# Third layer's cross-attention: rows of each head selected before the division

### Which function is being tuned?

```python
def _L2_xattn_ref(query, key, value, mask, Wq, bq, Wk, bk, Wv, bv, Wo, bo):
    B, T, H, NH = (4, 512, 256, 16)
    DK = H // NH
    ...
    scores = jnp.einsum('bhqd,bhkd->bhqk', q, k) / jnp.sqrt(jnp.asarray(DK, q.dtype))
    scores = jnp.where(mask[:, None, None, :], jnp.asarray(-1000000000.0, scores.dtype), scores)
    p_attn = jax.nn.softmax(scores, axis=-1)
    ctx = jnp.einsum('bhqk,bhkd->bhqd', p_attn, v)
    ctx = ctx.transpose(0, 2, 1, 3).reshape(query.shape[0], -1, NH * DK)
    return ctx @ Wo.T + bo
```

### What was edited?

The rows of the even head are selected from both halves of bank 6 (sums, then mixes), then those of the odd head are added to them; what is left is 128 columns of sums and 128 columns of mixes. The reciprocal is taken of these 128 sums, and a multiply of 128 columns writes `OT2`. Bank 6 now comes free at the end of the second combination; before, it came free at the end of the multiply by the reciprocal. `c.go` issues an instruction that signals the end of it, `c.settle` waits for all those issued so far, and `c.do` is both. `RECS2E`, `MIXED2` and `PART2` become two buffers of sums and mixes for each step.

```diff
--- before.py
+++ after.py
@@ -2246,7 +2246,7 @@
     work.at = at
     GATED_T = [work(512) for _ in range(4)]
     work.at = end_of_turned
-    RECS2E, MIXED2, PART2, OT2 = work(256), work(2, 2, SEQ), work(2, SEQ), [work(DC, P), work(DC, P)]
+    PARTS2, MIXED2, OT2 = [work(2, SEQ), work(2, SEQ)], [work(2, SEQ), work(2, SEQ)], [work(DC, P), work(DC, P)]
     LEAST2, HEAD_OF, SQUARES = [work(2) for _ in range(6)], work(2), work(TILES)
 
     def tiles_of(g):
@@ -2311,15 +2311,21 @@
         def divide(q):
             t, blk = q // 2, q % 2
             dve.wait_ge(S("l2x mixed"), q + 1)
-            c.do(nc.vector.reciprocal(RECS2E, bank(6)[:, 256:512]))
-            nc.vector.tensor_tensor(MIXED2.rearrange("p b s q -> p (b s q)"), bank(6)[:, 0:256], RECS2E, ALU.mult)\
-                .then_inc(S("l2x divided"), 1)
-            dve.wait_ge(S("l2x divided"), q + 1)
-            c.do(nc.vector.tensor_scalar(PART2, MIXED2[:, :, 0, :], HEAD_OF[:, 0:1], None, ALU.mult))
+            both = [bank(6)[:, 256 * n:256 * n + 256].rearrange("p (b s q) -> p b s q", b=2, s=2) for n in range(2)]
+            if q:
+                dve.wait_ge(S("l2x oT"), q)
+            for n in (1, 0):
+                c.go(nc.vector.tensor_scalar(PARTS2[n], both[n][:, :, 0, :], HEAD_OF[:, 0:1], None, ALU.mult))
+            c.settle()
+            for n in (1, 0):
+                nc.vector.scalar_tensor_tensor(MIXED2[n], both[n][:, :, 1, :], HEAD_OF[:, 1:2], PARTS2[n], ALU.mult, ALU.add)\
+                    .then_inc(S("l2x divided"), 1)
+            dve.wait_ge(S("l2x divided"), 2 * q + 2)
+            c.do(nc.vector.reciprocal(PARTS2[1], MIXED2[1]))
             if t >= 2:
                 dve.wait_ge(S("l2x y"), t - 1)
-            nc.vector.scalar_tensor_tensor(OT2[t % 2][:, blk, :].rearrange("p (b q) -> p b q", q=SEQ), MIXED2[:, :, 1, :],
-                                           HEAD_OF[:, 1:2], PART2, ALU.mult, ALU.add).then_inc(S("l2x oT"), 1)
+            nc.vector.tensor_tensor(OT2[t % 2][:, blk, :].rearrange("p (b q) -> p b q", q=SEQ), MIXED2[0], PARTS2[1], ALU.mult)\
+                .then_inc(S("l2x oT"), 1)
 
         def residual(t):
             dve.wait_ge(S("l2x y"), t + 1)
@@ -2531,7 +2537,7 @@
                                                     PT2[(4 * q + n) % 8][:, (2 * b + k) * P:(2 * b + k + 1) * P],
                                                     start=(k == 0), stop=(k == 1))
             last.then_inc(S("l2x mixed"), 1)
-            banks.until(6, S("l2x divided"), q + 1)
+            banks.until(6, S("l2x divided"), 2 * q + 2)
 
         def project(t):
             pe.wait_ge(S("l2x oT"), 2 * t + 2)
```

### Where does the old version spend its time?

One profiled execution on the slowest core, in us unless ns is written; L12 is line 12 of the kernel. 1 busy time (PEld: TensorE's weight loads), 2 busy tenths in 40 slices (PEclk: granted clock), 3 DMA queues, 4 the chain that ended last, 5 costly groups with the idle time before them and its releaser, 6 DMA issues. The chain is left out here.

```text
span 1913.9 us, 23488 instructions
## 1 busy us (share of the span) xinstructions
PE 1428.0 (75%) x8677; PEld 1022.8 (53%) x8678; DVE 752.0 (39%) x2558; ACT 540.8 (28%) x1176; POOL 265.3 (14%) x270
## 2 busy tenths in 40 slices
PE   6999998419994489315987999828999936629993
PEld 3567766317773255204665666527887713417772
DVE  7662456640103464895366641120111136720102
ACT  2223764102120235125354531102222112102120
POOL 0001443040003106100322100030000032030003
PEclk9999999759997689756999999959999967859996
DMA  5120000254441310000000000034555330014432
GB/s 220 45 105 6 13 18 1 100 206 146 129 146 58 71 32 1 1 0 34 12 23 23 13 1 0 1 118 150 183 183 177 128 132 1 35 63 145 132 133 77
DMA packets 59651, 146.52 MB, mean 77 GB/s; under 512 B 16181, under 2 KB 40786, under 8 KB 50834
## 3 DMA queue, kind: packets, MB, share of 16 engines
q1 hardware_dynamic: 54930, 132.43, 20.3%
q0 software_dynamic: 4608, 12.59, 2.1%
HBM read 124.09 MB, written 20.89 MB: 76 GB/s over the span
## 5 line engine op out<-in xcount | busy, mean ns | idle before, releaser
L347 PE MATMUL PS<-work 128*128 128x256 f32 (+4 forms) x2312 | 534.4, 391 | 13.7 <-PEq L272 10.9
L347 PEld LDWEIGHTS PS<-work 128*128 128x128 f32 (+2 forms) x2312 | 419.7, 184 | 118.1 <-issue 27.6
L1553 ACT ACTIVATE work<-PS,work 128x256 f32<-128x256 f32 (+2 forms) x248 | 121.8, 491 | 374.1 <-PE PS L347 374.1
L347 PE MATMUL PS<-XNT_all,params 128*128 128x512 f32 (+2 forms) x432 | 175.5, 553 | 7.3 <-DVE work L764 2.4
L1571 DVE TENSOR_TENSOR work<-PS,work 128x256 f32<-128x256 f32 (+2 forms) x78 | 33.0, 423 | 255.0 <-PE PS L347 255.0
L347 PE MATMUL PS<-params,work 128*128 128x256 f32 (+1 forms) x488 | 107.0, 367 | 31.9 <-DVE X L1808 19.6
L1588 POOL DMA_INDIRECT work<-slots_out,work x48 | 45.6, 951 | 611.1 <-SPq L1584 426.4
L1561 DVE COPY work<-PS 128x256 f32<-128x256 f32 (+2 forms) x56 | 22.3, 440 | 253.4 <-PE PS L1285 253.4
L347 PEld LDWEIGHTS PS<-XNT_all,params 128*128 128x128 f32 (+1 forms) x432 | 70.6, 184 | 78.3 <-issue 66.5
L347 PEld LDWEIGHTS PS<-params,work 128*128 128x128 f32 x488 | 82.5, 195 | 49.4 <-issue 34.1
L1285 PE MATMUL PS<-constants,work 128*128 128x128 f32 x156 | 25.3, 285 | 103.2 <-DMA work<-slots_in 103.0
(11 more groups left out here) (369 smaller groups left out, 2087.8 us busy)
## 6 DMA issues: line engine op xcount, KB each, us to landing
work<-l2f_experts SPq DMA_DIRECT2D x28, 1024.0 KB, 5.2
work<-l0f_experts SPq DMA_DIRECT2D x14, 1024.0 KB, 5.3
work<-l3f_experts SPq DMA_DIRECT2D x14, 1024.0 KB, 5.3
slots_out<-work SPq DMA_DIRECT2D x68, 128.0 KB
work<-ctxT SPq DMA_DIRECT2D x16, 512.0 KB, 8.4
work<-slots_in SPq DMA_DIRECT2D x62, 128.0 KB, 2.1
params<-params_e SPq DMA_DIRECT2D x1, 4354.0 KB, 31.6
XN_all<-ctx SPq DMA_DIRECT2D x8, 512.0 KB, 3.4
```

Source lines behind the costliest of these rows:

```text
L347: last = nc.tensor.matmul(out_, lhsT(i), rhs(i), start=(first and i == 0), stop=(last_ and i == n - 1))
L1553: nc.scalar.activation(HT[n % 2][:, j, :], PS[:, k % 4 * 512:k % 4 * 512 + size], ACT.Gelu, bias=B1[n % 2][:, j:j + 1]).then_inc(S("gelu"), 1)
```

### How long did it take before?

| what | before |
|---|---|
| time, median of 3 runs (lowest to highest) | 1918.79 us (1914.62 to 1919.2) |
| profiled execution, its own time | 1915.65 us |
| profiled execution, span | 1913.9 us |
| TensorE matmul busy, whole span | 1428.0 us (75%) |
| VectorE busy, whole span | 752.0 us (39%) |
| ScalarE busy, whole span | 540.8 us (28%) |
| 1040 to 1120 us (in the stage): TensorE, VectorE, ScalarE busy | 68.20, 52.28, 40.23 us |
| 1040 to 1120 us: granted TensorE clock, share of full speed | 0.98 |

### Did it help?

The edit hardly moved the run time (-0.21%).

The changed kernel takes 1912.21 us, the median of 9 runs (1910.52 to 1913.61). The kernel before, run again beside it, has a median of 1916.04 us over 9 runs (1910.73 to 1919.2). The ratio is 0.9979 with a 95% interval of 0.9969 to 0.9988, so the change is faster by 3.8 us, within 2.3 to 5.9 us. The profiled execution has a span of 1910.0 us, against 1913.9 before.

A forecast was written before the change was run, and what follows sets the result against it. In the third layer's cross-attention TensorE waits at bank 7 for VectorE's keeping of values; six divisions at 0.45 us give 2.7 us, with the last tile about 3, 7 at most: 1915.8 us, between 1910 and 1920.

The forecast's parts named there:

- Forecast 1915.8 us, about 3 us less: Whole kernel: 1915.8 us, between 1910 and 1920, from about 3 us gained in the third layer's cross-attention, 7 at most.
- The division of a tile's first, even quad is slack: Third layer's cross-attention: after this division the values wait 0.75 us for TensorE, so shortening it gains no time.
- 0.45 us saved per division: VectorE's division of a quad, 2.93 us before, gets 0.45 us shorter; 7 us of VectorE over 16 divisions.
- The half reciprocal: In each division, the reciprocal of 128 columns takes half of the 1.76 us for 256: 0.88 us.
- The rival of a division that grows by 0.3 us: Large fixed part in small reciprocal and PSUM reads, 1.8 us lost on the path, lower TensorE clock: 1925 us; slower, chance 0.07.
- the sum of 2.57 us: New division: half reciprocal 0.88, selections 0.29 each, combinations 0.35 each, multiply 0.29, three gaps of 0.04; against 2.93 us.
- the further 0.09 taken off for overlap: In each division, the selections, and the combinations, should overlap a little, so 0.45 us saved was taken.
- 2.7 us on the path (six odd divisions), 3 with the end of the stage: Divisions ahead of the values in tiles 1 to 6: six times 0.45, 2.7 us; with the last tile about 3.
- slow rival: Division grows by 0.3 us, 1.8 us lost on the path, lower TensorE clock in a later slice: 1925 us; slower, chance 0.07.

### Why was the prediction right, and where its terms missed?

The main cause is the one forecast. TensorE waits at bank 7 until VectorE has kept the values in it, and half of a tile's values are kept only after the division of an odd quad (the second quad of a tile, counted from 0); this division became 0.36 us shorter. It took 2.93 us and takes 2.57. A tile took 21.95 us and takes 21.60, and the whole stage took 170.12 us and takes 168.18. With the odd quads alone changed, a tile took 21.60 us and the kernel 1913.12 us; with the even quads alone, 21.95 and 1916.66 us; with one multiply added to the odd divisions, so that they were about as long as before, 21.92 and 1916.44 us; with the reciprocal left out of them, 20.72 us a tile.

- *Forecast 1915.8 us, about 3 us less.* Measured 1912.21 us, 3.8 us less than the 1916.04 us of the kernel before in the runs beside it (2.3 to 5.9). The size of the gain fits, in part by luck: in the traces the stage, on which the forecast rests, gave 1.94 us, and the rest came from elsewhere. The time is lower than forecast mainly because the forecast subtracted from a median of three runs, 1918.79 us, which nine runs put at 1916.04.
- *The division of a tile's first, even quad is slack.* Right in the tiles: VectorE's wait for TensorE there grew from 0.75 to 1.07 us. Near the end of the stage the even division counts too: with the even quads alone changed, the last two even divisions lay 16.15 us apart instead of 16.52, 0.37 us once.
- *0.45 us saved per division.* This term was mis-sized: 0.36. The half reciprocal took 0.954 us, not 0.88, and a selection 0.344 us from PSUM (the memory of the banks), where 0.29 was taken over from a selection in SBUF (the memory of the work buffers, 0.286). The rival of a division that grows by 0.3 us, with a large fixed part in the small reciprocal, did not come: that part is about 0.16 us (0.954 less 128 columns at 6.2 ns). The overlap of the independent steps, 0.08 us a pair, made up for the longer steps. So the sum of 2.57 us, which counted no overlap, came out right by errors that cancel, and the further 0.09 taken off for overlap did not come. VectorE saved 5.6 us in all, not 7.
- *2.7 us on the path (six odd divisions), 3 with the end of the stage.* The stage took 1.94 us less; in a second pair of kernels, with idle work added behind the stage, 2.1 less. The tiles but the fourth and the end of the stage gave 2.4 us. In tile 4, where TensorE waits 4.8 us while VectorE normalises, about 0.5 us was lost: the 75 products after that wait ran at a granted clock of 0.53 instead of 0.64 and took 0.8 us longer. This loss is not owed to the odd divisions: with the even quads alone changed the clock in that place was 0.51, and with the odd divisions as long as before 0.50.
- *No term for TensorE's clock.* The forecast adds up the stage alone and has a lower clock only in its slow rival; this is the step that failed. In the profiled execution the expert gate's 32 products, about 125 us later, took 3.85 us instead of 6.97, at a granted clock of 0.94 instead of 0.50. With 2.2 us of idle work put in front of the gate the changed kernel's products took 6.97 us, and those of the kernel before took 4.33. This does not replace the main cause: with the odd divisions as long as before the products took 3.98 us too in the one trace, and that kernel is no faster than the kernel before (ratio 0.9995, 0.9984 to 1.0007). How much of the 3.8 us between the medians is the gate stays open: each kernel was traced in one execution, the clock does not keep step with the program (from 172 to 176 us, where all traced kernels run the same instructions, the granted clock was between 0.60 and 0.85), and the kernel before with the idle work did not get faster (1918.4 us).

On the selection: the Trainium skill's page "VectorE: DVE Perf Modes", section "Why PSUM operands drop a tier", says that an operand in PSUM keeps VectorE from its faster mode, to one element at a time for 32-bit floats. The traces agree in the direction: the selection of 128 columns took 0.286 us from SBUF and 0.344 us from PSUM, while the combination, which reads two tensors, took 0.351 us with both in SBUF and 0.347 us with one in PSUM.

### What carries over to other kernels?

A shorter piece of work pays only where the next engine waits behind it: here half of the divisions gave almost nothing for what they saved, and one row of the timeline with the wait and its releaser told which half. Where a change is worth a few microseconds in two thousand, compare the period of the loop in the traces (21.95 against 21.60 us) as well as the times; one execution of the kernel before differs from another by more than 8 us here (1910.73 to 1919.2). Before a later stage's gain is counted, look at its granted clock: with the reciprocal left out of the odd divisions the stage was 4.2 us shorter than in the changed kernel, and the span of its one trace 0.8 us longer.

### What did the runs show of the hardware?

The reciprocal on VectorE costs far more per column than its other work: from SBUF it took 1.753 us for 256 columns (in the idle work put in front of the gate) and 0.954 for 128, some 6.2 ns a column (0.799 us over 128), where a multiply took 0.425 and 0.292 us, 1.0 ns a column. From PSUM the 256 columns took 1.758 us, so there the place of the operand made next to no difference.

A short burst of products met one clock or the other in otherwise like executions. The expert gate's 32 products ran after a wait of TensorE of 9.4 us before and 9.8 after, and after 16 transposes that took 3.67 us at a granted clock of 0.50 (1.2 GHz) in both kernels; then they took 6.97 us at a granted clock of 0.50 or 3.85 us at 0.94. What sorts the eight traced kernels is how long after the last fall of the granted clock from 1.00 to 0.50 the transposes began: 6.0 to 6.5 us where the products then took 3.85 to 4.33 us, and 4.4, 5.3, 5.7 or 8.1 us where they took 6.97. With 2.2 us of idle work ahead of them, the transposes of the kernel before moved from 4.4 to 6.5 us behind the fall, and its products went from 6.97 to 4.33 us; those of the changed kernel moved from 6.0 to 8.1 us, and its products from 3.85 to 6.97. The Trainium skill's page "TensorE: Matmul & The Clock Gate", section "What's actually happening", says that the watch of TensorE's clock gate runs on freely and does not start anew with the kernel, so that the point where the clock changes varies from run to run. The traces agree: from 172 to 176 us, far ahead of every change, the granted clock was 0.75 in the kernel before, 0.73 in the changed one and 0.60 to 0.85 in the other six.
